# Statistics on 128 partitions, an opening of warm-up matmuls, and low halves made by an adding DMA

**Profiler page.** One profiled execution on the slowest core, in us unless ns is written; L12 is line 12 of the kernel. 1 busy time (PEld: TensorE's weight loads), 2 busy tenths in 40 slices (PEclk: granted clock), 3 DMA queues, 4 the chain that ended last, 5 costly groups with the idle time before them and its releaser, 6 DMA issues.

```text
span 1195.7 us, 16038 instructions; the slowest of 8 cores (1191.2 to 1195.7 us)
## 1 busy us (share of the span) xinstructions
PE 1176.0 (98%) x6388; PEld 988.7 (83%) x6388; DVE 977.6 (82%) x1152; ACT 584.4 (49%) x982; POOL 134.3 (11%) x245
## 2 busy tenths in 40 slices
PE   7999999999999999999999999999999999999998
PEld 6888888777777777777777777777799999999998
DVE  3477755699999999999899999998875786777887
ACT  4133333666575756575656666553120444333455
POOL 2011102001010101010101011010200111111100
PEclk9999999999999999999999999999998999999999
DMA  9889975375767566665757575556949888988624
GB/s 238 242 236 253 245 197 154 98 180 147 202 141 192 133 188 157 179 164 155 183 152 171 160 184 141 143 114 141 286 136 247 246 244 249 269 257 248 198 115 162
DMA packets 44170, 225.57 MB, mean 189 GB/s; under 512 B 6940, under 2 KB 8197, under 8 KB 28054
## 3 DMA queue, kind: packets, MB, share of 16 engines
q0 software_dynamic: 20704, 119.95, 39.5%
q1 hardware_dynamic: 23130, 101.53, 30.0%
q10 hardware_dynamic: 262, 3.07, 0.9%
HBM read 147.10 MB, written 77.41 MB: 188 GB/s over the span
## 4 chain that ended last, share of the span: by engine, by line
PE 87%; DVE 9%; ACT 2%; issue 1%; DMA 1%; ACTq 0%; DVEq 0%
PE banks L769 47%; PE banks L1034 15%; PE banks L969 10%; PE banks L785 8%; DVE v_sum_a L1093 4%; DVE v_sum_b L1093 3%; PE banks L754 1%; PE banks L842 1%; DVE x_turned L1079 1%; PE banks L890 1%; PE banks L861 1%; PE banks L821 1%; ACT x_turned L1425 1%; DMA v_x<-in_lag_t 1%; ACT v_last_tap L1491 0%
## 5 line engine op out<-in xcount | busy, mean ns | idle before, releaser
L769 PE MATMUL banks<-x_moving,x_turned 128*128 128x480 f32 x3072 | 750.6, 399 | 0.0
L769 PEld LDWEIGHTS banks<-x_moving,x_turned 128*128 128x128 f32 x3072 | 580.6, 189 | 152.0 <-issue 66.0
L1093 DVE SCALAR_TENSOR_TENSOR v_sum_b<-v_rows_b,v_dw,v_sum_b 96x1024 f32<-96x1024 f32 (+1 forms) x161 | 271.5, 1710 | 14.4 <-ACT v_sum_b L1487 11.8
L1093 DVE SCALAR_TENSOR_TENSOR v_sum_a<-v_rows_a,v_dw,v_sum_a 96x1024 f32<-96x1024 f32 (+2 forms) x168 | 272.9, 1647 | 10.5 <-ACT v_sum_a L1487 7.3
L1607 ACT ACTIVATE y<-banks,bias_all 128x128 f32<-128x128 f32 x384 | 110.0, 370 | 162.4 <-PE banks L1034 160.0
L1425 ACT ACTIVATE x_moving<-x_turned_raw 128x768 fp32r<-128x768 f32 x110 | 87.7, 835 | 117.7 <-PE banks L769 111.6
L1355 DVE TENSOR_TENSOR bands<-constants,spread 128x264 f32<-128x264 f32 x384 | 140.7, 425 | 0.7 <-PE banks L1034 0.2
L785 PE MATMUL banks<-v_x,w_fold 96*96 96x512 f32 x256 | 131.6, 594 | 2.4 <-ACT v_rows_a L1465 2.3
L1079 DVE TENSOR_TENSOR x_turned<-x_turned_raw,x_turned 128x1152 fp32r<-128x1152 f32 x64 | 86.4, 1350 | 54.6 <-ACT x_turned L1425 54.5
L969 PE MATMUL banks<-out_w,v_in 97*128 97x128 f32 x1016 | 124.4, 282 | 0.6 <-DVE x_even L1312 0.6
L969 PEld LDWEIGHTS banks<-out_w,v_in 97*128 97x128 f32 x1016 | 121.0, 199 | 0.8 <-issue 0.7
(11 more groups left out here) (227 smaller groups left out, 661.6 us busy)
## 6 DMA issues: line engine op xcount, KB each, us to landing
x_turned_raw<-in_x_tiles SPq DMA_DIRECT2D x64, 576.0 KB, 6.8
v_x<-in_x POOLq DMA_DIRECT2D x48, 768.0 KB, 11.0
v_in<-v SPq DMA_DIRECT2D x32, 768.0 KB, 8.0
v<-v_last_tap POOLq DMA_DIRECT2D x31, 768.0 KB, 11.8
x_in<-in_x_blocks SPq DMA_DIRECT2D x24, 768.0 KB, 10.6
out<-y POOLq DMA_DIRECT2D x72, 256.0 KB, 7.1
v<-v_sum_a POOLq DMA_DIRECT2D x16, 768.0 KB, 7.7
v<-v_sum_b POOLq DMA_DIRECT2D x16, 768.0 KB, 8.0
```

Of the source, the lines that this page charges most:

```text
L769: ins = nc.tensor.matmul(bank(k)[:, 0:LAGN], xt[:, slot, start:start + 128], xm[:, p, first:first + 5, :].rearrange("p s c -> p (s c)"), s ...
L1093: return nc.vector.scalar_tensor_tensor(made, rows, v_dw[:, t:t + 1], made, ALU.mult, ALU.add)
```

**Old kernel.**

| what | value |
| --- | --- |
| time, median of 3 | 1197.09 us (1195.99 to 1197.37) |
| profiled execution | 1197.51 us; span of the slowest core 1195.7 us |
| TensorE busy | 1176.0 us, 98% |
| VectorE busy | 977.6 us, 82%; in the slices of 300 to 800 us 95 to 97% |
| ScalarE busy | 584.4 us, 49%; between 300 and 800 us about 62% |
| VectorE, low halves | 64 of 1350 ns, 86.4 us |
| ScalarE, first copy for the moving operand ends | 6.71 us |
| ScalarE, last copy that block 0 needs ends | 16.61 us |
| TensorE, block 0 begins / last block ends | 22.20 us / 823.4 us |
| DMA share, 300 to 800 us | 0.55 to 0.67 |

**Task.**

```python
# x: (8, 96, 256, 256)
x = x + L0(group_norm(x))    # 32 groups
x = x + L1(group_norm(x))
# L0: qkv = depthwise3x3(conv1x1(x)); q, k, v split; q, k divided by their norms over all pixels;
#     attn = softmax(q k^T * scale) over channels, 6 heads; out = conv1x1(attn v)
# L1: 3x3 depthwise convolution whose taps come from the mean of x through two small layers
```

**Patch.** Statistics: x is read as 24 loads of 128 partitions (four units of 96 channels are three loads), one every 3.5 blocks from block 10, and two small sets of three matmuls with constant matrices put the partitions' moments together. The deadline of the statistics moves from block 111 to 94 and v's first pair from block 122 to 105.

Opening: the nine sets of coefficients before block 0 are gone; all thirteen are made behind the blocks 4, 6, ... 28. Before block 0 TensorE executes 40 matmuls whose results nobody reads.

Low halves: the high half is now stored negated. From the first row whose low half falls into v's phase on, GpSimd issues a DMA that adds the negated high half to the raw row in SBUF, and ScalarE copies the sum into the low half. Before that row VectorE adds instead of subtracting. The constant selection matrices take the sign up. The loads of x for v and the stores of the ninth tap move from GpSimd's queue to SyncE's, and v is kept in DRAM unit by unit.

```diff
-STATS_FROM = 8
-STATS_STEP = 3.15
-EARLY = 111
-V_FIRST = 122
-COEFS_FIRST = 9
+STATS_FROM = 10
+STATS_STEP = 3.5
+EARLY = 94
+V_FIRST = 105
+STATS_LOADS = C * NU // 128
+STATS_SETS = 3
+COEFS_FROM = 4
+COEFS_STEP = 2
+WARM = 40
...
+ADDED_FROM = next(row for row in range(HALO, HALO + BH) if low_block(row) >= V_FIRST)
...
+def adds_by_block():
+
+    events = [(low_block(row) - 1, "row", row) for row in range(ADDED_FROM, HALO + BH)]
+    events += [(pair_block((u + 1) * UP - 1) + 3 + int(V_STEP * UP), "unit", u) for u in range(LATE)]
+    return sorted(events)
...
+            for _, kind, n in loads_by_block():
+                if kind == "row":
+                    row_load(n)
+                elif kind == "unit":
+                    if n < 2:
+                        stats_done(sp)
+                    else:
+                        sp.wait_ge(v_made, (n - 1) * UP)
+                    sp.dma_start(xv[n % 2][:, :], x_units[n]).then_inc(xv_loaded[n % 2], 16)
+                else:
+                    sp.wait_ge(v_last_made, n + 1)
+                    sp.dma_start(v_dram[n].rearrange("c j n -> c (j n)"), v_last_tap[:, :]).then_inc(v_last_stored, 16)
...
-            for u in range(2, NU):
-                v_load(u)
-                v_store(u - 2)
-            v_store(LATE - 1)
+            for _, kind, n in adds_by_block():
+                if kind == "unit":
+                    v_store(n)
+                else:
+                    pool.wait_ge(hi_written, inner_before(n + 1))
+                    pool.dma_start(raw[:, n % RAW_RING, :], xt[:, n % RING, 0:LINE].bitcast(f32),
+                                   accum_op=ALU.add).then_inc(lo_added[n % 4], 16)
...
-            for d in range(COEFS_FIRST):
-                lag_coefs(d)
+            pe.wait_ge(xm_written, 1)
+            for _ in range(WARM):
+                nc.tensor.matmul(bank(T_BANK)[0:C, 0:LAGN], xm[:, 0, 0, :], xm[:, 0:5, 0, :], start=True, stop=True)
...
-                step(nc.tensor.matmul(small[0:C, 0:2], const_("avg_sum", C), st0[:, :], start=True, stop=True))
+                    for first, table in ((4, STATS_SETS), (0, 0)):
+                        for k in range(STATS_SETS):
+                            ins = nc.tensor.matmul(small[0:C, first:first + 2],
+                                                   stats_const[:, (table + k) * C:(table + k + 1) * C],
+                                                   moments[:, k, :], start=(k == 0), stop=(k == STATS_SETS - 1))
+                    step(ins)
...
-                                        xt[:, row % RING, 0:LINE].bitcast(f32), ALU.subtract).then_inc(lo_written, 1)
+                                        xt[:, row % RING, 0:LINE].bitcast(f32), ALU.add).then_inc(lo_written, 1)
...
-                    copy(xt[:, row % RING, 0:LINE], raw[:, row % RAW_RING, :]).then_inc(hi_written, 1)
+                    copy(xt[:, row % RING, 0:LINE], raw[:, row % RAW_RING, :], scale=-1.0).then_inc(hi_written, 1)
 
             def tail(row):
 
+                if row >= ADDED_FROM:
+                    low_added(eng, row)
+                    copy(xt[:, row % RING, LO_LINE:LO_LINE + LINE], raw[:, row % RAW_RING, :]).then_inc(lo_written, 1)
                 eng.wait_ge(lo_written, row - HALO + 1)
```

More of the change, by code:

```diff
@@ L122, in lows_after, with low_block, pair_block, loads_by_block @@
     row = block // PHASES + 5
-    return [row] if block % PHASES == LOW_AT and is_inner(row) else []
+    return [row] if block % PHASES == LOW_AT and is_inner(row) and row < ADDED_FROM else []
+def low_block(row):
+    return (row - FIRST_ROWS) * PHASES + LOW_AT
+ADDED_FROM = next(row for row in range(HALO, HALO + BH) if low_block(row) >= V_FIRST)
+def pair_block(n):
+    return V_FIRST + int(n * V_STEP)
+def loads_by_block():
+    events = [(low_block(row - RAW_RING) + PHASES, "row", row) for row in range(RAW_RING, TROWS)]
+    for u in range(NU):
+        events.append((pair_block((u - 1) * UP - 1) + 1 if u >= 2 else EARLY - 2, "unit", u))
+    for u in range(LATE):
+        events.append((pair_block((u + 1) * UP - 1) + 2, "last", u))
+    return sorted(events)
+def adds_by_block():
+    events = [(low_block(row) - 1, "row", row) for row in range(ADDED_FROM, HALO + BH)]
+    events += [(pair_block((u + 1) * UP - 1) + 3 + int(V_STEP * UP), "unit", u) for u in range(LATE)]
+    return sorted(events)
 def tails_after(block):
@@ L131, in coefs_after @@
 def coefs_after(block):
-    return [COEFS_FIRST + block] if COEFS_FIRST + block < NL else []
+    return [d for d in range(NL) if COEFS_FROM + d * COEFS_STEP == block]
 def stats_after(block):
-    return [i for i in range(NU) if STATS_FROM + int(i * STATS_STEP) == block]
+    return [i for i in range(STATS_LOADS) if STATS_FROM + int(i * STATS_STEP) == block]
 def pairs_after(block):
@@ L243 @@
 for _name, _n in (("ident", 128), ("avg_sum", C), ("off_head", C),
-                  ("counts", NL), ("ones", 128), ("near", MC), ("direct", len(DIRECT) * C), ("mirror", len(MIRROR) * C)):
+                  ("counts", NL), ("ones", 128), ("near", MC), ("direct", len(DIRECT) * C), ("mirror", len(MIRROR) * C),
+                  ("group_means", STATS_SETS * C), ("channel_sums", STATS_SETS * C)):
     CONSTS[_name] = (_at, _at + _n)
@@ L248 @@
 LATE_CONST = CONSTS["direct"][0]
+STATS_CONST = CONSTS["group_means"][0]
 def constants():
@@ L261, in constants @@
     p = np.arange(128)
+    for k in range(STATS_SETS):
+        held_by = (32 * k + p) % C
+        part("group_means")[:, k * C:(k + 1) * C] = (held_by[:, None] // CPG == c[None] // CPG) / (4 * CPG)
+        part("channel_sums")[:, k * C:(k + 1) * C] = (held_by[:, None] == c[None]) * (H * W / 4)
     part("avg_sum")[:C] = (c[:, None] // CPG == c[None] // CPG) / (CPG * H * W)
@@ L269, in constants @@
             for j, chunk in held(k, sign * dx, kinds):
-                part(name)[j * CHUNK + np.arange(CHUNK), i * C + chunk * CHUNK + np.arange(CHUNK)] = 1.0
+                part(name)[j * CHUNK + np.arange(CHUNK), i * C + chunk * CHUNK + np.arange(CHUNK)] = (
+                    -1.0 if LOADS[k][2][j][0] == "H" else 1.0)
     return t
@@ L296 @@
                "taps_turned", "bias_row", "spread"])
-DVE_STEPS = (["moments0", "mean_sq0", "sums0", "squares0", "mean0", "meansq0", "var0", "vareps0", "rstd0", "fold_diag0",
+DVE_STEPS = (["moments0a", "moments0b", "moments0", "mean_sq0", "squares0", "sums0", "mean0", "meansq0", "var0", "vareps0", "rstd0", "fold_diag0",
               "fold0", "folded_qk", "ring_taps", "row_sums", "col_sums", "out_rows2", "out_rows1", "out_cols2", "out_cols1", "corner_rows2",
@@ L316, in at, with build @@
     return steps.index(name) + 1
-def build(nc, x, x_tiles, x_first, x_blocks, x_bottom, x_edge, x_cols, qkv_wT, dw_t, lag_t, dw_rep, dw_v, proj_wT, w1T, bn, w2T, b2, bias,
+def build(nc, x, x_units, x_tiles, x_first, x_blocks, x_bottom, x_edge, x_cols, qkv_wT, dw_t, lag_t, dw_rep, dw_v, proj_wT, w1T, bn, w2T, b2, bias,
           const, select, out, out_edges):
@@ L327, in build @@
     coef_dram = nc.dram_tensor("coef", [C, NL, 2 * QK], f32, kind="Internal").ap()
-    v_dram = nc.dram_tensor("v", [C, H // 2 + 1, 2 * W], f32, kind="Internal").ap()
+    v_dram = nc.dram_tensor("v", [NU, C, UB, 2 * W], f32, kind="Internal").ap()
+    v_bottom_dram = nc.dram_tensor("v_bottom_rows", [C, 2 * W], f32, kind="Internal").ap()
     with ExitStack() as ctx:
@@ L346, in build @@
         taps = sb("taps", [C + TAPS, 3 * C])[C:C + TAPS, :]
-        moments = sb("moments", [C, 4])
+        moments = sb("moments", [128, STATS_SETS, 2])
+        mean_sq = sb("mean_sq", [128, STATS_SETS])
         st0 = sb("st0", [C, 2])
@@ L360, in build @@
         edge_cols = sb("edge_cols", [K1, 4, H + 2])
-        ring_w = sb("ring_w", [K1, TAPS, 3 * C])
-        lags = sb("lags", [K1, NL, K1])
+        ring_room = sb("ring_w", [128, TAPS, 3 * C])
+        ring_w = ring_room[0:K1, :, :]
+        stats_const = ring_room[:, :, :].rearrange("p t a -> p (t a)")[:, 0:2 * STATS_SETS * C]
+        lags_room = sb("lags", [128, NL, K1])
+        lags = lags_room[0:K1, :, :]
         coef_v = sb("coef_v", [C, NL, C])
-        stats = lags[:, :, :].rearrange("p d c -> p (d c)")[0:C, 0:NU * UP * 6].rearrange("p (n s) -> p n s", s=6)
+        stats = lags_room[:, :, :].rearrange("p d c -> p (d c)")[:, 0:STATS_LOADS * UP * 6].rearrange(
+            "p (k n s) -> p k n s", k=STATS_SETS, s=6)
         row4, col4 = sb("row4", [C, 4]), sb("col4", [C, 4])
@@ L377, in build @@
         v_stage = ExitStack()
-        xv_room = sb("v_x", [C + TAPS, 2, U * W], stack=v_stage)
+        xv_room = sb("v_x", [128, 2, U * W], stack=v_stage)
         xv = [xv_room[0:C, i, :] for i in range(2)]
-        taps_lag = xv_room[C:C + TAPS, :, :].rearrange("t i n -> t (i n)")[:, 0:NL * 3 * C].rearrange(
-            "t (d a) -> t d a", d=NL)
         vb = [sb(f"v_rows_{n}", [C, UB + 1, WB, 2], stack=v_stage) for n in "ab"]
```

(67 more changed lines are left out.)

**Predicted.** The prediction took TensorE to bound the kernel up to its last image row. An opening saving of 9.6 us, less 1.6 us for statistics nearer their deadline, gave 8 us less: 1189 us, range 1183 to 1204.

**After the run.** Change in run time: +1.2%.

The changed kernel takes 1211.55 us (median of 5, 1209.88 us the lowest) against 1197.32 us; the ratio is 1.0115 (95% interval 1.0102 to 1.0128), so it is 1.2% slower. The profiled execution took 1211.55 us; its slowest core spans 1209.7 us. In some executions of every kernel, cores of one die run at a lower granted clock than the others and take longer (the changed kernel's longest was 1290.28 us), and the ratios leave these out, but for two executions of the run with v's schedule of before.

A forecast was written before the change was run, and what follows sets the result against it.

The forecast's parts named there:

- TensorE is full in v's phase, and relieving VectorE saves nothing: v's phase: TensorE has no room, so taking the low halves from VectorE should by itself save nothing.
- an opening and a deduction: Whole kernel: 9.6 us saved before and in the first blocks, 1.6 us taken off for statistics, net 8 us less.
- Blocks start at 17.7 us, after a warm-up of 11.0 us: Opening: forty warm-up matmuls from 6.7 us take 8.6 us plus 2.4 us lost to slow pace; blocks follow at 17.7 us.
- A set of coefficients costs 0.8 us, half of before: Opening: each of thirteen coefficient sets, now between blocks, takes half of 1.6 us, 10.4 us in all.
- 1.6 us off for statistics that come late: Before v's phase: statistics finish nearer their deadline, with transfers already at 0.96 share; 1.6 us of the saving is lost.
- The strongest way to the slower side: v's phase: adding DMA queues behind v's add, ScalarE waits, TensorE stalls 0.5 us in some 50 rows; 1206 us; slower overall 0.24.
- The second way: Opening blocks: coefficient matmuls, now between blocks, bring back TensorE's half pace; no size or own chance, slower overall 0.24.
- The forecast of 1189 us: Whole kernel: net 8 us less than before, range 1183 to 1204 us, chance of faster 0.70.

**Why the prediction was wrong.**

**What made the kernel slower.** From the start of v's phase, ScalarE copies each row's low half, which VectorE made before: 48 more copies of 1155 ns. ScalarE works in the order of its program, and in some rows this copy stood between the beginning of a unit of v (four pairs of its rows) and the keeping of v's next pair, the copy out of TensorE's banks that TensorE needs before it can go on. There ScalarE's work grew from 9.39 to 10.54 us, where already 9.39 us was 0.8 us too long. TensorE's idle time before v's matmuls grew from 2.4 to 16.9 us. The cause is shown from both sides: with the copy alone and no adding DMA the kernel took 1211.49 us, as the full change (1211.55 us); with the adding DMA alone and no copy it took 1194.76 us; and with both, but the step that holds the copy (wait for the add, copy, two tail copies) put four blocks later in ScalarE's program, 1187.65 us.

The Trainium skill states the order as a rule: "ScalarE/VectorE/GpSimdE queues are strict FIFO" (PSUM — Partial Sum Buffer, section Engine vs sequencer instructions). The trace agrees: ScalarE kept the pair at the end of a chain of 10.54 us without a pause.

**A second loss, from the clock.** After some of the long waits the granted clock fell to 0.50, the lower of its two levels (1.2 GHz), for 3.4 us. On the slowest core that happened three times within the block loop, each time right behind a wait of about 2 us, at a cost of half of 3.4, estimated at 1.7 us each. The windows of the changed kernel (us, then PE busy, PEld, DVE, ACT, POOL, granted clock, DMA share, GB/s) show one such drop and a stretch behind it:

```profile
262.20:265.60 3.40, 3.40 (x10) 2.85 (x9) 3.36 (x4) 0.77 (x1) 0.00 (x0) 0.50 1.05 277
267.00:270.40 3.40, 3.40 (x15) 2.53 (x14) 3.36 (x2) 1.70 (x3) 0.00 (x0) 1.00 0.02 6
```

The sum for the slowest core is -5.5 us (opening) + 14.5 us (waits, 16.9 - 2.4) + 5.1 us (three drops) - 1.7 us (behind the block loop the changed kernel's core spent 6.8 us at the lower clock, the one before 10.2 us) = 12.4 us of the 14.0 us between the spans. The other 1.6 us show when one counts from the start of one block matmul to the start of the next, from block 90 to the last block. So counted the changed kernel took 21.2 us more: 15.6 us around v's pairs, 1.1 us more than the idle time says; 0.8 us at the statistics' new small matmuls; and 4.7 us in the rest, where the three drops are. With the opening and the stretch behind the loop that is 14.0 us to within 0.1 us.

**Point by point.**

- *TensorE is full in v's phase, and relieving VectorE saves nothing.* Right as far as the runs go. With VectorE's low halves back and no add, VectorE was 93 to 95% busy instead of about 80%, and the kernel was faster than the full change, not slower. Whether the later tail would reach 1187.65 us with VectorE's low halves too was not tried.
- *The sum held an opening and a deduction, nothing else.* This is the step that failed. The sum priced what the change takes from VectorE and left out what it gives to ScalarE: 48 copies, 55 us. That treats ScalarE, 62% busy in that stretch, as an engine with room. A mean busy share does not show whether one stretch between two deadlines is full. The trace of before showed that it was: TensorE's matmuls waited three times for ScalarE's kept rows, 0.8 us each, and its weight loads nine times (waits: us in total, times, longest us). The prediction used the 2.4 us only to show that TensorE is full; they also meant that ScalarE had nothing to spare.

```profile
PE banks L785 <- ACT v_rows_a L1465: 2.3, 3, 0.8
PEld banks L785 <- ACT v_rows_a L1465: 6.1, 9, 1.2
```

- *Blocks start at 17.7 us, after a warm-up of 11.0 us.* Nearly right: the warm-up began at 5.41 us, not 6.7 us, took 10.93 us, and the blocks started at 16.34 us.
- *A set of coefficients costs 0.8 us, half of before.* Mis-sized. Twelve block matmuls and one set repeat every 3.79 us (23.07 to 26.86 us); the twelve take 12 x 0.2155 = 2.59 us, so a set takes 1.2 us. Thirteen sets cost 5.2 us more than forecast, and the opening saved 5.5 us at block 90, not 9.6 us.
- *1.6 us off for statistics that come late.* They didn't: TensorE shows no wait for them, although their deadline is 17 blocks earlier. What they did cost is their own matmuls, which the sum left out: from one block matmul to the next it is 1.18 us around them (at 157.37 us), against 0.34 us before (at 185.08 us), so 0.8 us.

```profile
157.37 1.10 PE L853 MATMUL banks<-moments,ring_w 128*96 128x2 f32 x12
```
```profile
185.08 0.25 PE L799 MATMUL banks<-st,constants 96*96 96x2 f32 x2
```

- *The strongest way to the slower side: ScalarE waits for the adding DMA behind v's add, v's results are kept late, 1206 us.* The path, in-order ScalarE and late kept rows, is the one that was measured. The cause named for it was the wrong one: ScalarE waited for adds five times, 9.6 us in all, and the full slowdown came with no add at all. Its size was wrong as well: 0.5 us in each of 50 rows are 25 us, which makes 1214 us of 1189 us, not 1206 us, and the waits measured were 13, of 0.5 to 2.0 us, 16.9 us in all. The likelihood given to this side, 0.24, was too small for a path whose first sign was in the trace.
- *The second way: coefficient matmuls between the blocks bring the half pace back.* They did not; twelve block matmuls beside them take 2.88 us, at full pace.
- *The forecast of 1189 us.* That the kernel with the later tail took 1187.65 us does not confirm it. At the last block its slowest core was 8.7 us ahead of that of the kernel before: 4.9 us from the opening, 4.6 us around v's pairs (counted from block matmul to block matmul, as above), less 0.8 us for the statistics' matmuls. The 4.6 us had been lost by the kernel before itself, where ScalarE kept pairs late, and the sum did not have them.

**What to carry to other kernels.**

When work moves to an engine that works in order, don't ask for its mean busy share; lay out its steps between two results that the bottleneck waits for, and compare their length with the time the bottleneck needs. A handful of short waits of the bottleneck for that engine in the profile before means that those stretches have no reserve. What is added there is paid in full: in the stretch shown, a copy of 1.15 us turned a wait of 0.78 us into one of 1.92 us. The remedy can be a change of place alone: one step put four blocks later turned 1211.55 into 1187.65 us with the same work.

**What the runs showed of the hardware.**

- Short waits can cost clock. On the eight cores of the changed kernel's profile there were 40 waits of TensorE of about 2 us in front of v's matmuls, five on each core; 17 of them were followed by 3.4 us at a granted clock of 0.50, and none of the other, shorter waits, 1.3 us at most, was. Core 0 had the same waits, no drop within the block loop, and a span of 1203.3 us; core 2 had three drops there and a span of 1209.7 us.
- Forty matmuls of 480 columns ahead of block 0 took 10.93 us, 2.3 us more than at 0.2155 us each, and the blocks behind them were at full pace. In the kernel before, TensorE had been busy with 9-row coefficient matmuls for 14 us before block 0, and block 0 still took twice as long. I did not try the warm-up without the moved coefficients, so what brings up the pace is not shown.
- A ScalarE copy of 128x1152 took 1153 to 1157 ns, by the mean of each run. The Trainium skill's figure for an SBUF to SBUF operation of ScalarE, 224 cycles plus one per element at 1.2 GHz (VectorE: DVE Perf Modes, section on the TRN2 errata), gives an estimate of 1147 ns, which agrees.
- 48 adding DMAs of 576 KB within SBUF, 7.9 us each from issue to landing, beside the loads and stores that ran before, did not slow the kernel measurably (1194.76 with, 1194.17 us without).
